# Linear attention: the values' first eviction trades places with the high part of the first head's scores

### What is the reference?

```python
qkv = silu(hidden_states @ qkv_w.T)            # per head: q, k, v of 128 each
scores = einsum('bhnd,bhmd->bhnm', cq, ck) * diag_decay
intra  = einsum('bhnm,bhmd->bhnd', scores, cv)
inter  = einsum('bhnd,bhde->bhne', cq * q_decay, kv)
kv     = kv * block_decay + einsum('bhnd,bhne->bhde', ck * k_decay, cv)
attn   = intra + inter                          # rms-normed over all heads
out    = sigmoid(hidden_states @ gate_w.T) * norm_w * attn @ out_w.T
```

### What does the change do?

"EV" of the first half moves ahead of "SL" of the first head, "S" and "SS" of the second. TensorE has no part in "EV" and "SL", so its order stays. ScalarE now evicts the values' first half (two Silus) and then copies the scores' high part. VectorE now does the values' low part, the scores' low part, and then the second head's sum and decay; before, the values' low part came last of these.

```diff
         if now:
             plan.append(("V", g, 0))
+        if now:
+            plan.append(("EV", g, 0))
         if mid:
             plan += [("SL", g - 1, 0), ("S", g - 1, 1), ("SS", g - 1, 1)]
-        if now:
-            plan.append(("EV", g, 0))
         if old:
             plan.append(("OUT", g - 2))
         if now:
             plan.append(("V", g, 1))
```

### What does the profiler show before the change?

One profiled execution on the slowest core, in us unless ns is written; L12 is line 12 of the kernel. 1 busy time (PEld: TensorE's weight loads), 2 busy tenths in 40 slices (PEclk: granted clock), 3 DMA queues, 4 the chain that ended last, 5 costly groups with the idle time before them and its releaser, 6 DMA issues.

```text
span 1705.9 us, 28233 instructions; the slowest of 8 cores (1611.4 to 1705.9 us)
## 1 busy us (share of the span) xinstructions
PE 1561.9 (92%) x10556; PEld 1428.2 (84%) x10556; DVE 1206.0 (71%) x2212; ACT 1071.8 (63%) x1701; POOL 909.9 (53%) x774
## 2 busy tenths in 40 slices
PE   6899999999889998989898999989897999999987
PEld 5787888887889898889898989889895888888885
DVE  4677767676667777777776777777776477776766
ACT  3554454455666666776766666766764677767765
POOL 2455555555566667666666666666502345555520
PEclk9999999999999999999999999999998999999988
DMA  5122222211322222222222222222220544454543
GB/s 138 21 52 71 71 67 65 51 17 28 100 53 63 55 53 65 53 54 64 53 61 57 53 53 65 53 63 54 52 87 7 179 149 148 149 149 149 154 155 107
DMA packets 102216, 133.80 MB, mean 78 GB/s; under 512 B 27104, under 2 KB 70112, under 8 KB 102080
## 3 DMA queue, kind: packets, MB, share of 16 engines
q1 hardware_dynamic: 79552, 129.12, 24.2%
q0 software_dynamic: 22528, 2.86, 6.0%
HBM read 131.31 MB, written 0.62 MB: 77 GB/s over the span
## 4 chain that ended last, share of the span: by engine, by line
PE 75%; DVE 11%; ACT 7%; issue 5%; another core or an unknown queue 1%; DMA 1%; SPq 0%; ACTq 0%; DVEq 0%
PE banks L1065 36%; PE bank L462 6%; PE bank L464 6%; PE bank L463 6%; PE banks L462 5%; PE banks L463 5%; PE banks L464 5%; DVE plain_b L1255 2%; PE banks L715 2%; DVE plain_c L1646 2%; DVE banks L1241 1%; PE bank L1423 1%; DVE plain_c L1643 1%; PE bank L1093 1%; ACT L1541 1%
## 5 line engine op out<-in xcount | busy, mean ns | idle before, releaser
L1022 POOL DMA_INDIRECT a_rows<-in_codebook_dram,codes_at x576 | 603.9, 1048 | 412.6 <-PE bank L464 149.7
L1065 PE MATMUL banks<-rounded_b 128*128 128x256 f32 x5568 | 704.7, 286 | 3.9 <-ACT rounded_b L1164 3.0
L1065 PEld LDWEIGHTS banks<-rounded_b 128*128 128x128 f32 x5568 | 687.6, 193 | 10.8 <-issue 4.9
L1241 DVE COPY_PREDICATED banks<-plain_b,banks 128x512 f32<-128x512 int32 x348 | 242.4, 697 | 199.6 <-PE banks L1065 153.6
L1174 ACT ACTIVATE plain_b<-banks 128x512 f32<-128x512 f32 x348 | 208.2, 598 | 232.1 <-DVE banks L1241 136.0
L468 POOL TENSOR_TENSOR rounded_cl<-plain_cw,rounded_cw 128x1024 fp32r<-128x1024 f32 x64 | 164.5, 2590 | 248.9 <-ACT rounded_cw L1411 248.9
L1255 DVE COPY_PREDICATED plain_b<-plain_b 128x1024 f32<-128x1024 int32 (+3 forms) x352 | 249.6, 709 | 1.7
L1164 ACT ACTIVATE rounded_b<-fp_b,one 128x1024 fp32r<-128x1024 f16 x174 | 198.9, 1143 | 0.1
L1156 ACT ACTIVATE fp_b<-fp_b,less_row 128x1024 f16<-128x1024 f16 x174 | 198.4, 1140 | 0.0
L1022 POOL DMA_INDIRECT early_b<-in_codebook_dram,codes_at x128 | 140.8, 1100 | 68.9 <-PE banks L1065 38.4
L1230 DVE TENSOR_SCALAR rounded_b<-fp_b,row_number 128x1024 fp32r<-128x1024 f16 x174 | 131.7, 757 | 1.4 <-PE bank L464 1.4
(11 more groups left out here) (202 smaller groups left out, 2971.4 us busy)
## 6 DMA issues: line engine op xcount, KB each, us to landing
fp_b<-code_rows_dram SPq DMA_DIRECT2D x87, 512.0 KB
a_rows<-in_codebook_dram,codes_at POOLq DMA_INDIRECT x576
plain_a<-in_w_q_dram SPq DMA_DIRECT2D x8, 1024.0 KB
plain_a<-in_w_o_dram SPq DMA_DIRECT2D x8, 1024.0 KB
plain_cw<-in_l_k_dram SPq DMA_DIRECT2D x16, 512.0 KB, 6.0
plain_cw<-in_l_v_dram SPq DMA_DIRECT2D x16, 512.0 KB, 4.2
plain_cw<-in_l_q_dram SPq DMA_DIRECT2D x16, 512.0 KB, 4.3
plain_cw<-in_l_g_dram SPq DMA_DIRECT2D x16, 512.0 KB, 4.1
```

Of the source, the lines that this page charges most:

```text
L1022: pool.indirect_dma_start(fetched(t)[0:m, at:at + CODE], None, codebook, bass.IndirectOffsetOnAxis(ap=codes_at[0:m, t, c:c + 1], axis=0)). ...
L1065: op = pe.matmul(candidates(n)[:, strip, :], row_hot[:, m % HOT_RING, blk, at:at + P], part[:, blk, :], start=blk == 0 and i == 0, stop=bl ...
L1241: dve.copy_predicated(candidates(n)[:, :, 0:half], mask[:, LEVELS - 1, first + at:first + at + STRIPS].unsqueeze(2).to_broadcast([P, STRIP ...
```

### How fast was the old version?

| | |
|---|---|
| time, median of 3 (lowest to highest) | 1706.54 us (1698.92 to 1714.82) |
| profiled execution | 1707.7 us, span 1705.9 us (core 3, the slowest of 1611.4 to 1705.9) |
| PE, DVE, ACT, POOL busy | 1561.9, 1206.0, 1071.8, 909.9 us |
| 1430 to 1450 us, four middle groups' pace | PE 19.10, DVE 13.82, ACT 13.73, POOL 9.55 us busy, granted clock 1.00 |
| start of "SS" of the first head, one group to the next | 1407.06, 1427.91, 1448.74 us |

### Did it help?

Change in run time: +1.4%.

| | before | after |
|---|---|---|
| median of 18 runs each | 1712.76 us | 1738.66 us |
| ratio, 95% interval | | 1.0141 [1.0107, 1.0174] |
| profiled execution, span of the slowest core | 1705.9 us (core 3) | 1726.9 us (core 1) |
| cores 4 to 7 in the profiled execution | 1611.4 to 1626.1 us | 1631.1 to 1634.7 us |
| first to last decay product on VectorE, core 4: 15 groups | 314.5 us | 334.3 us |

The account below looks back on a forecast made before the run. TensorE was taken to bound the linear attention: 1.0 us a group won, 1.5 lost, perhaps 0.3 added, so 8 to 12 us more; with a faster case given somewhat less weight, the forecast was 1711 us, range 1694 to 1722.

Parts of the forecast that it names:

- TensorE's stop for the Silus of the values' first half goes: Linear attention, TensorE: ScalarE's Silus start at 1430.1 and end before TensorE needs them; about 1.0 us a group, 15 us won.
- GpSimd gets its turn between VectorE's two subtractions: VectorE, linear attention: first subtraction ends at 1434.0, second near 1436.8, where it ended at 1434.03; given somewhat more weight.
- the other case: VectorE keeps its turn for both subtractions; second head's low part near 1438.9, 0.3 to 0.8 us a group won; less weight.
- The second head's low part is ready 1.9 us later and TensorE stops 1.5 us for it: Linear attention, second head: low part ends at about 1440.1 instead of 1438.2; TensorE wants it at 1438.6, waits 1.5 us.
- 0.5 to 0.8 us more a group, 8 to 12 us in all: Linear attention, 15 groups: 1.0 us won, 1.5 lost, perhaps 0.3 more from ScalarE's later steps, if GpSimd gets its turn.
- The forecast of 4 us: Whole kernel: predicted 1711 us, range 1694 to 1722, with 0.86 for a change within 1%.
- the sum: Linear attention, each group: 1.0 us won, 1.5 lost, perhaps 0.3 added by ScalarE's later steps; +0.5 to +0.8 us.

### Why was the prediction wrong in size and right in direction?

The kernel got slower by 1.4%, 24 us; forecast were 4 us (1711 us), and at most 1722, with a chance of 0.10 for a loss of over 1%. The main cause is VectorE's new order: its two subtractions for the values' and the scores' low parts now stand one behind the other while GpSimd subtracts the weights. They take 5.69 us where two take 1.47 with GpSimd idle, and the second head's scores become ready too late. With VectorE left in its old order and ScalarE alone in the new one, 15 groups of the attention took 295.2 us, against 314.5 before and 334.3 after the change. With VectorE alone in the new order they took 322.4 us, 8 more than before, at a granted clock of 1.00. Both orders together cost 12 us more than that, because TensorE then idles 1.6 us at one place and its clock falls behind about half of these stops. Point by point:

- **TensorE's stop for the Silus of the values' first half goes: right.** It fell from 14.8 us in 15 waits to 1.5 us in 2.
- **GpSimd gets its turn between VectorE's two subtractions: right, but given only somewhat more weight than the other case.** The prediction had both cases open, as in the trace of before no two subtractions of VectorE follow each other while GpSimd subtracts. After the change the two took 2.88 us each, each ending just behind one of GpSimd's instructions. Holding GpSimd's third subtraction back brought the pair to 3.50 us and the 15 groups to 308.9; cutting GpSimd's instructions in two brought them to 2.42 and 298.9 us. The Trainium skill, page "SBUF — State Buffer", section "SBUF: two separate sides", says that of a VectorE instruction with two inputs in SBUF and a GpSimd instruction that reads SBUF, the one that starts first gets the shared ports for the whole instruction and the other blocks. The runs agree, as VectorE's wait shrank with the length of GpSimd's instruction while the work stayed the same.
- **The second head's low part is ready 1.9 us later and TensorE stops 1.5 us for it: right.** The second head's high part came 7.48 us behind the first's instead of 5.59, and TensorE stopped 1.6 us (22.9 us in 14).
- **0.5 to 0.8 us more a group, 8 to 12 us in all: right for the groups without a fall of the clock.** They take 21.53 us, 0.68 more than 20.85. With the stop filled by six unused matmuls, the 15 groups took 322.5 us, 8 more than before.
- **The forecast of 4 us: below that sum.** It was set between this case and the other, in which VectorE keeps its turn and 0.3 to 0.8 us a group is won; the other did not come. The 8 to 12 us of this case alone, on 1706.5, would end at 1718.5 at most, still within the stated range; the 12 us of the clock lead out of it.
- **The step that failed: the sum held no term for the granted clock.** It counted a stop as costing its own length (1.0 us won, 1.5 lost). Behind 8 of 14 stops on core 1, TensorE ran at 0.50, its lower level of 1.2 GHz, for 3.4 us, and the group took 22.97 us, 1.44 more. The difference between the changed kernel and the one with the stop filled, 334.3 less 322.5, is 11.8 us, some eight such falls.

The trace of before had a warning, behind its single stop of 2.15 us, in the attention's first groups (TensorE, core 3):

```profile
1348.01 0.58 PE L462 MATMUL banks<-rounded_cw,x_hi 128*128 128x256 f32 x1 [2.15 <-ACT plain_c L1553]
...
1348.60 0.42 PE L464 MATMUL banks<-rounded_cw,x_lo 128*128 128x256 f32 x1
1348.82 0.41 PE L462 MATMUL banks<-rounded_cw,x_hi 128*128 128x256 f32 x1
...
1351.69 0.28 PE L462 MATMUL banks<-rounded_cw,x_hi 128*128 128x256 f32 x1
1351.81 0.29 PE L463 MATMUL banks<-rounded_cl,x_hi 128*128 128x256 f32 x1
```

For 3 us, matmuls of 256 columns start 0.21 us apart instead of 0.12, while the later stops of 0.9 us left the clock at 1.00. The Trainium skill, page "TensorE: Matmul & The Clock Gate", section "What's actually happening", says "the default state is throttled, and activity releases the throttle"; the filled stop agrees, at 1.00 from 1360 to 1540 us where the changed kernel has 0.96.

So the 19.8 us of the attention are 8 us of lateness beyond what the old stop cost, and 12 us of clock. The 4 us left to the measured 24 lie within its interval. In the whole time, the filled stop alone moved the ratio from 1.0141 [1.0107, 1.0174] to 1.0017 [0.9976, 1.0058]. Not settled is why the clock falls behind some of these stops and not behind others. On core 1 it fell behind all five stops of 1.65 to 1.68 us and behind two of the eight of 1.54 to 1.57 (and behind the first, of 2.1). But each of the longer follows a group without a fall and each of the shorter one with a fall, so the 0.1 us and what went before it cannot be told apart there. Cores 0, 3 and 5 have one stop each of 1.64 or 1.65 us that follows a group with a fall, and behind these the clock stayed at 1.00; that speaks against the length alone, but no run here tests it.

### What carries over to other kernels?

An order of steps shared by several engines moves on all of them at once: cost the move for each engine by itself, and try it on the one that gains (here ScalarE) while the other keeps its place. Effects of two engines need not add up, so run each alone and both together. When you put two instructions of an engine one behind the other, look for a neighbour whose long instructions they wait out; such instructions, if off the critical path, can be cut or held back. And where TensorE will newly stop for longer than before, look for what its clock did behind the longest stops in the trace of before: here a fall cost 1.44 us on top of a stop of 1.6.

### What did the runs show of the hardware that I had not expected?

- With one stop of about 1.6 us in each group, the granted clock fell to 0.50 behind 8 of 14 of them; stops of 0.9 us (before), 0.7 us (GpSimd's third subtraction held back), and 1.0 and 0.35 us in one group (VectorE's order alone) left it at 1.00. Six matmuls whose results nobody reads, put into the stop, kept it at 1.00 and saved 11.8 us.
- Cutting GpSimd's subtractions of 1024 columns into two of 512 took two VectorE subtractions from 5.69 to 2.42 us and cost GpSimd 1.3 us a group for the three that run beside them (8.02 to 9.34).
- A gain of 19 us on every core of one die (ScalarE's order alone) moved the time of the chip by a ratio of 0.9974 [0.9933, 1.0016] only. The slowest cores lie on the other die, and their times vary by more than that (core 1 of the kernel before: 1691.7 to 1721.3 us); its attention began 13 us apart in the profiled executions of before and after, core 4's 1 us. So the trace of the stage tells more than the time of the whole.
